# Edge scores of the GATv2 layers: a further wait for PE at each gather slot

## The diff under test

On entering each slot POOL waits for one more semaphore value: PE's count `made`, at the unit of the group three before the slot's first group. For slot 0 that is g3 of the turn before, for slot 1 g5 of the turn before, for slot 2 g1 of the same turn. POOL's loop is split in three for this: turn 0, whose slots 0 and 1 have no such wait, turns 1 to 4, which count by the early numbering of eight units a turn, and turns 5 to 33, which count by `unit(..., False)`. The last numbering also stands in turn 5 for a group of turn 4.

```diff
@@ -2492,15 +2492,29 @@
                 pool.wait_ge(put, 16)
                 for k in range(TB):
                     pool.wait_ge(tab_put[k], 16 * ((NWR + TB - 1 - k) // TB))
-                with pool.Fori(0, NK // 2) as i:
+                def seen(i, k, early):
+                    m = (k * GS - 3) % NG
+                    back = 1 if k * GS < 3 else 0
+                    n = EARLY.index((0, m)) if early else m
+                    pool.wait_ge(made, unit(i - back, n, early) + EACH)
+
+                def turn(i, early, first):
                     for k in range(SLOTS):
                         pool.wait_ge(index_in[k], i * 16 + 16)
                         pool.wait_ge(used[k], i + 1)
                         pool.wait_ge(stored[k], i * 16 + 16)
+                        if not first or k * GS >= 3:
+                            seen(i, k, early)
                         pool.sem_inc(staged, 1)
                         for j in range(KS):
                             pool.indirect_dma_start(rows[:, k, j, :], None, g.node_rows,
                                                     bass.IndirectOffsetOnAxis(stage[:, k, j:j + 1], 0)).then_inc(got[k], 16)
+
+                turn(0, True, True)
+                with pool.Fori(1, ST) as i:
+                    turn(i, True, False)
+                with pool.Fori(ST, NK // 2) as i:
+                    turn(i, False, False)
 
             @block.tensor
             def _(pe):
```

## The computation

```python
xl = (x @ Wl + bl).reshape(n_nodes, H, C)
xr = (x @ Wr + br).reshape(n_nodes, H, C)
e = jax.nn.leaky_relu(xl[src] + xr[dst], NEG_SLOPE)
alpha = jnp.einsum('ehc,hc->eh', e, att)
...
```

## Where the time went without the edit

| | |
|---|---|
| time, median of 3 runs | 6820.45 us (6814.78 to 6825.67) |
| profiled execution: time, span | 6814.7 us, 6813.1 us |
| mean granted TensorE clock | 0.758 |
| POOL gathers of this stage (L2502) | 1632, mean 946 ns, 1543.6 us busy |
| DVE add, product, reduce (L2629, L2621, L2652) | 625.7, 641.7 and 620.6 us busy |
| PE matmuls of this stage (L2555) | 3264, 1250.1 us busy |

### Its profile

How to read it: one execution, slowest core, us unless ns; L and a number is a source line. 1 busy time by engine, 2 the same in 40 slices (tenths; PEclk the granted TensorE clock), 3 DMA queues, 4 the chain that set the end, 5 groups by cost and what they waited for, 6 DMA issues and landing times. The chain is left out here.

```text
span 6813.1 us, 97868 instructions
## 1 busy us (share of the span) xinstructions
PE 4312.2 (63%) x25290; PEld 3537.7 (52%) x25291; DVE 4730.2 (69%) x7258; ACT 2354.3 (35%) x3587; POOL 3719.5 (55%) x4217
## 2 busy tenths in 40 slices
PE   5888888110178946666645666664797666665597
PEld 2788888110067846666643333333795333333496
DVE  4677777688621137777756988887575998887674
ACT  5556555116522216666632111211221112111221
POOL 3677777000200037777754777774554777775453
PEclk9555555555578978888867988887896888888796
DMA  8899998985477843434325777775764777776562
GB/s 323 242 268 269 263 268 257 250 228 182 181 297 267 304 137 120 149 113 150 118 76 141 191 201 201 202 201 125 147 139 117 191 201 202 201 201 166 120 143 63
DMA packets 1472082, 1296.21 MB, mean 190 GB/s; under 512 B 1257993, under 2 KB 1297567, under 8 KB 1459038
## 3 DMA queue, kind: packets, MB, share of 16 engines
q1 hardware_dynamic: 902378, 671.59, 32.9%
q0 software_dynamic: 167008, 441.69, 24.3%
q10 hardware_dynamic: 402580, 181.62, 9.6%
HBM read 942.23 MB, written 351.27 MB: 190 GB/s over the span
## 5 line engine op out<-in xcount | busy, mean ns | idle before, releaser
L2502 POOL DMA_INDIRECT rows_p<-node_rows,stage_i x1632 | 1543.6, 946 | 647.9 <-issue 632.2
L2555 PE MATMUL psZ<-parts_r,hot_t 128*128 x3264 | 1250.1, 539 | 726.8 <-DVE lz L2621 715.4
L2555 PEld LDWEIGHTS psZ<-parts_r,hot_t 128*128 128x128 f32 x3264 | 717.2, 230 | 1259.0 <-issue 1105.4
L731 POOL DMA_INDIRECT rows_s<-hpx,hpST x784 | 740.2, 944 | 251.6 <-issue 239.9
L1961 POOL DMA_INDIRECT both<-table,srcI x784 | 740.2, 944 | 244.5 <-issue 238.5
L2629 DVE TENSOR_TENSOR psZ<-psZ,rows_p 128x1320 f32<-128x1320 f32 x408 | 625.7, 1534 | 230.1 <-DMA rows_p<-node_rows,stage_i 187.9
L749 PE MATMUL psP<-window,pair_hot 128*128 x3136 | 672.6, 404 | 104.6 <-DVE pair_run L828 68.0
L2585 ACT ACTIVATE near<-locs,node_lane 128x1536 bf16<-128x1536 uint8 x136 | 214.2, 1575 | 1489.3 <-DMA locs<-loc_rows 1489.1
L749 PEld LDWEIGHTS psP<-window,pair_hot 128*128 128x128 f32 x3136 | 648.7, 314 | 124.0 <-issue 123.6
L2936 PE MATMUL ps_steps<-A,xs 128*65 128x125 f32 x5184 | 580.1, 272 | 137.5 <-DVE A L2954 92.6
L2621 DVE SCALAR_TENSOR_TENSOR lz<-psZ,att 128x1320 f32<-128x1320 f32 (+2 forms) x428 | 641.7, 1499 | 8.4
(11 more groups left out here) (543 smaller groups left out, 7029.7 us busy)
## 6 DMA issues: line engine op xcount, KB each, us to landing
tile<-adj SPq DMA_DIRECT2D x168, 781.2 KB, 5.2
xs<-x_src SPq DMA_DIRECT2D x432, 128.0 KB, 3.1
x_src<-rows_p SPq DMA_DIRECT2D x204, 256.0 KB, 4.0
hpx<-stage ACTq DMA_DIRECT2D x25, 2048.0 KB, 7.1
window<-hpx SPq DMA_DIRECT2D x196, 256.0 KB
dst_runs<-pair_run SPq DMA_DIRECT2D x28, 1792.0 KB
eaT<-in_ea SPq DMA_DIRECT2D x28, 1792.0 KB, 13.4
adj<-tile SPq DMA_DIRECT2D x42, 781.2 KB
```

Source lines behind the costliest of these rows:

```text
L731: pool.indirect_dma_start(rows[:, k, j, :], None, g.hpx, bass.IndirectOffsetOnAxis(g.hpST[:, x * K + j:x * K + j + 1], 0)).then_inc(got[k] ...
L2502: pool.indirect_dma_start(rows[:, k, j, :], None, g.node_rows, bass.IndirectOffsetOnAxis(stage[:, k, j:j + 1], 0)).then_inc(got[k], 16)
L2555: last = pe.matmul(psZ[:, n % 2, j, 0:ZH], hot[:, k, col * CE:(col + 1) * CE], parts[:, bass.ds(at[col], 1), :].rearrange("p o c -> p (o c)"),
```

## A guess before measuring

The 29 late turns were taken as bound by POOL, the five early ones by DVE and PE; a loss of 9.8 us in each of two layers gave 6820.5 + 19.6 = 6840 us, range 6830 to 6851 us.

## Timing with the edit

Change in run time: +0.34%.

The kernel takes 6844.97 us (median of 9 runs, 6837.18 to 6856.46) against 6821.85 us before (10 runs): a ratio of 1.0034, with a 95% interval of 1.0024 to 1.0044. That is 23.1 us slower, with 16 to 30 us inside the interval.

A forecast was written before the change was run, and what follows sets the result against it.

The forecast's parts named there:

- late turns are bound by POOL, and the wait is free there: 29 late turns: POOL's gathers take 30.0 us a turn, DVE's passes 26 us; PE's unit is ready some 3 us or more before POOL arrives.
- PE has g4 of turn 4 at 3822 us, so POOL enters turn 5 some 13 us late: Entry of turn 5: its first slot waits for PE's g4, estimated at 3822 us; POOL had entered at 3809.06 us.
- turn 6 is 9.8 us late, and this stays to the end of the layer: Entry of turn 6: 3852 us instead of 3842.3 us; POOL never waits afterwards, so each layer loses 9.8 us.

## Afterwards

### Why the prediction was right

The main cause of the 23.1 us is that the new wait takes from POOL part of its lead over DVE, once in each layer, at the border between the five early turns, which DVE and PE pace, and the late turns, which POOL paces. With the change POOL enters turn 6 at 198.8 us after the first gather in both layers, where it was 188.8 and 189.2 us: 19.6 us in all. Its gathers of the two layers span 19.5 us more. Nothing is added behind that entry: from turn 6 to the last gather it is 838.5 to 839.2 us in layer 1 in all seven profiles, with the waits and without.

**The step "late turns are bound by POOL, and the wait is free there": right.** Turn 21 of layer 1 with the change shows it. Its second slot waits for g5 of turn 20. These are PE's last two matmuls of that group, DVE's add of it, and POOL's first gather of the slot:

```profile
4311.66 0.72 PE L2569 MATMUL psZ<-parts_r,hot_t 128*128 x2
...
4315.11 1.53 DVE L2643 TENSOR_TENSOR psZ<-psZ,rows_p 128x1320 f32<-128x1320 f32 x1
...
4318.71 0.94 POOL L2510 DMA_INDIRECT rows_p<-node_rows,stage_i  x1 [0.30 <-issue]
```

PE has finished at 4312.38 us and POOL enters the slot 6.3 us later, after the usual gap of 0.30 us; the prediction had put this margin at 3 us or more. With the waits only in turns 9 to 33, that is 75 of 100 in each layer, the kernel took 1.0001 times the time of before (0.9990 to 1.0012). The cut of POOL's loop costs nothing that can be seen either: this kernel's was cut in two, and in one cut in three, with the waits in turns 0 to 4 only, the gap at the border of turn 5 was 0.30 us in both layers.

**The step "PE has g4 of turn 4 at 3822 us, so POOL enters turn 5 some 13 us late": right.** It was 13.3 us, counted from the layer's first gather. A kernel with this one wait in each layer and no other had POOL standing there for 14.69 us in layer 1, lost 16.2 us over the gathers of the two layers, and took 1.0038 times the time of before (1.0020 to 1.0056; by the medians 1.0021).

**The step "turn 6 is 9.8 us late, and this stays to the end of the layer": right.** 10.1 and 9.6 us were seen at that entry, and 10.1 and 9.4 us at the last gather. Three of the 13 us are no loss: the kernel before took 33.2 us from the entry of turn 5 to that of turn 6, as it was itself still held there, and the changed one 30.0 us, with POOL issuing without a stop.

**What was mis-told.** The prediction put everything on turn 5's wait, and called the wait free in late turns without a word on where the lead ends. Without a wait at turn 5 POOL still has its lead at turn 6. With the waits only in turns 6 to 33 the kernel still lost 8.9 us of gather span and took 1.0016 times the time of before (1.0005 to 1.0027), by one wait of 6.57 us in layer 1 at turn 6. With the waits only in turns 0 to 4 it lost 11.3 us. One wait at turn 5 lost 16.2 us. The three add up to 36.4 us, but the whole change loses 19.5 us. They aren't terms of a sum: each sets an earliest time for the same engine, and the latest of these times decides. For turn 6 of layer 1 the three kernels have 194.6, 194.9 and 197.1 us, and the whole change 198.8 us, near the latest; the last 1.7 us of that is not explained beyond the scatter of such entries. So taking away one group of waits would not have given back its own price.

**What stays open.** The measured loss, 23.1 us, has an interval of 16 to 30 us; the traces account for 19.5 us of it, and the rest can't be told from scatter. In seven profiles of kernels with the same code ahead of this stage its start alone moved over 20 us.

### What to carry to other kernels

An engine that runs ahead in one phase and sets the pace in the next carries its lead over the border as real time: a wait that costs nothing in either phase, since the other engine is slower in the first and the signal long there in the second, costs at the border up to the lead that it takes away. Price such a wait by the moment at which the later bottleneck enters its phase, not by its count or by the idle time put down to it. And where a loop's numbering changes at the border, look at which unit the wait means there: here it was one unit more, and some 5 of 19.5 us by the traces, which is hardly above their scatter.

### What was unexpected in the hardware

Two things about POOL's waits were not expected. A further wait on a value made from a loop register adds nothing measurable between two gathers: the gap is 0.30 us with three waits at a slot's entry and with four. And the profile names PE's signal at gathers in the middle of a slot, as here with all the waits in place, five gathers into a slot that began at 3792.28 us:

```profile
3798.54 0.94 POOL L2510 DMA_INDIRECT rows_p<-node_rows,stage_i  x1 [0.30 <-PE psZ L2569]
```

There is no wait in the program at that place. With the waits in turns 9 to 33 only, all 65 gaps of the two layers that are put down to PE lie inside a slot, none at an entry, and each is the usual gap. In the turn 21 shown above PE is named at 4312.45 us, at the first gather after the 4312.38 us at which it finished, and not at the entry of 4318.71 us where the wait stands. So what a timeline names as the end of an idle time has to be read with the program beside it, and the name is not a price. How far POOL's sequencer is ahead of the gathers isn't shown by these runs.

Of a gather as such, the Trainium skill's page "DMA: Bandwidth & Descriptors", section "Issuing engine by pattern", names GpSimd for indirect transfers. All 1632 gathers of this stage are on POOL, in agreement with it, but no run here tries another engine. With 0.946 us for each and 0.30 us between them, POOL sets the pace of the late turns, and that is why its lead matters here.
